# A two-layer graph network kernel: layer norm, one-hot scatter, sum lists and slab widths rearranged

### Which function is being tuned?

```python
def _sage_conv_max(x, src, dst, W_l, W_r, b, num_nodes):
    msgs = x[src]
    aggr = jax.ops.segment_max(msgs, dst, num_segments=num_nodes)
    aggr = jnp.where(jnp.isfinite(aggr), aggr, 0.0)
    out = aggr @ W_l + b + x @ W_r
    norm = jnp.linalg.norm(out, axis=-1, keepdims=True)
    return out / jnp.maximum(norm, EPS)
...
def _rgcn_layer(x, W, SW, b, src, dst, rel):
    xt = jnp.einsum('nd,rde->rne', x, W)
    msg = xt[rel, src]
    agg = jax.ops.segment_sum(msg, dst, num_segments=x.shape[0])
    return jax.nn.relu(agg + x @ SW + b)
...
h = jnp.maximum(_layernorm(x, axis=-1), 0.0)
x = x + _L0_gnn_ref(h, ...)   # two max layers, relu after each
h = jnp.maximum(_layernorm(x, axis=-1), 0.0)
x = x + _L1_gnn_ref(h, ...)   # two sum layers
```

### Which lines change?

The load of x, the first layer norm and the split of h move ahead of the flag: centering behind the first rank lookup, the rest behind the second. The one-hots wait field by field, in a new order of the fields. A scatter matmul takes 128 stationary and 102 moving columns instead of 68 and 57 or 64, with five windows to a PSUM bank and five banks to each of the ten groups. The sum tables are stored after the fourth slab load of max layer 0 and loaded back after the eighth; their lists are turned in that layer's tail. A slab is 3128 columns wide instead of 3200; the first two one-hot slabs are made by VectorE. In the sum layers all six gathers of a window stand ahead of the scatters of the window before.

```diff
@@ -1300,15 +1300,19 @@
+PARTS, PW, MOVING = 5, 5, 102
+SLOT_CHUNKS = 2 * GRP * PARTS
+HOT_ROWS = HI_ROWS + 2 * LPL
-HALF_N = NPAD // 2
+BANK_N = 391
+HALF_N = 4 * BANK_N
+NC = 2 * HALF_N
-WSPLIT = ((0, 7), (7, 6), (13, 6), (19, 6))
-FIELDS = ("lane", "tile", "b", "cell", "mhi", "mlo", "c", "key", "shi", "slo")
+FIELDS = ("mhi", "b", "cell", "mlo", "lane", "tile", "shi", "c", "slo", "key")
@@ -1343,7 +1346,7 @@
 def made_by_vector(k):
-    return k % 3 == 2
+    return k % 3 == 2 or k < 2
 def made_before(k, vector):
...
@@ -1580,16 +1587,21 @@
                     sp.dma_start(tile[a:z, :], d[a * K:z * K].rearrange("(p k) -> p k", k=K)).then_inc(edges_in, 16)
                 sp.dma_start(tile[P - 1:P, 0:TAIL], d[(P - 1) * K:EDGES].rearrange("(p k) -> p k", p=1)).then_inc(edges_in, 16)
             sp.dma_start(pk_d[P * K:PK_ROWS * PK_W].rearrange("(r c) -> r c", c=PK_W), pad_e[:, :]).then_inc(words_out, 16)
+            sp.wait_ge(x_pad, 1)
+            sp.dma_start(x0[:, 0:13, :], x_tiles[:, 0:13, :]).then_inc(x_in, 16)
+            sp.dma_start(x0[:, 13:FT, :], x_tiles[:, 13:FT, :]).then_inc(x_in, 16)
+            sp.dma_start(x0[0:rest_n, FT, :], x[FT * P:NODES, :]).then_inc(x_in, 16)
             sp.wait_ge(words_ready, 1)
             sp.dma_start(pk_d[0:P * K].rearrange("(p k) -> p k", k=K), typ_e[:, :]).then_inc(words_out, 16)
 
         def fast_sp(sp):
-            x_tiles = x[0:FT * P, :].rearrange("(i l) d -> l i d", l=P)
-            rest_n = NODES - FT * P
-            sp.dma_start(x0[:, 0:13, :], x_tiles[:, 0:13, :]).then_inc(x_in, 16)
-            sp.dma_start(x0[:, 13:FT, :], x_tiles[:, 13:FT, :]).then_inc(x_in, 16)
-            sp.wait_ge(x_pad, 1)
-            sp.dma_start(x0[0:rest_n, FT, :], x[FT * P:NODES, :]).then_inc(x_in, 16)
+            def store_table(t, tile):
+                sp.dma_start(table[t][0:FT * P, :].rearrange("(i l) d -> l i d", l=P), tile[:, 0:FT, :]).then_inc(table_out[t], 16)
+                sp.dma_start(table[t][FT * P:NODES, :], tile[0:rest_n, FT, :]).then_inc(table_out[t], 16)
+
+            sp.wait_ge(h_ready, 1)
+            store_table(0, h0)
+
             for tile, w in ((w_l[0], W_l1), (w_r[0], W_r1), (w_l[1], W_l2), (w_r[1], W_r2), (w_s[0], sl1), (w_s[1], sl2)):
                 sp.dma_start(tile[:, :], w).then_inc(weights_in, 16)
             for tile, b in ((b_max[0], sb1), (b_max[1], sb2)):
@@ -1618,16 +1623,24 @@
             sp.wait_ge(lists_clear, 3)
             sp.dma_start(lists[0:NW, :, :], left_d.rearrange("f w h l -> w f (h l)")).then_inc(lists_in, 16)
 
-            sp.wait_ge(scat_out, 8 * GRP)
-            sums = sum_st[0:HI_ROWS, :].rearrange("p (w c) -> p w c", c=2 * LPL)
-            sp.dma_start(lane_d.rearrange("w i c -> i w c"), sums[0:FT, :, 0:CAP]).then_inc(sums_out, 16)
-            sp.dma_start(key_d.rearrange("w i c -> i w c"), sums[FT:2 * FT, :, 0:CAP]).then_inc(sums_out, 16)
-            for f in range(3):
-                at = 2 * NT + LPH * f
-                sp.dma_start(left_s_d[f].rearrange("w h l -> h w l"), sums[at:at + LPH, :, CAP:CAP + LPL]).then_inc(sums_out, 16)
-            sp.wait_ge(sums_out, 80)
-            sp.dma_start(lists_s[0:NW, :, :], left_s_d.rearrange("f w h l -> w f (h l)")).then_inc(sums_in, 16)
-            sp.dma_start(keys_w[0:NW, :], key_d.rearrange("w i c -> w (i c)")).then_inc(sums_in, 16)
+            def store_sums():
+                sp.wait_ge(scat_out, SLOT_CHUNKS)
+                sums = sum_st[0:HI_ROWS, :].rearrange("p (w c) -> p w c", c=2 * LPL)
+                sp.dma_start(lane_d.rearrange("w i c -> i w c"), sums[0:FT, :, 0:CAP]).then_inc(sums_out, 16)
+                sp.dma_start(key_d.rearrange("w i c -> i w c"), sums[FT:2 * FT, :, 0:CAP]).then_inc(sums_out, 16)
+                for f in range(3):
+                    at = 2 * NT + LPH * f
+                    sp.dma_start(left_s_d[f].rearrange("w h l -> h w l"), sums[at:at + LPH, :, CAP:CAP + LPL]).then_inc(sums_out, 16)
+
+            def load_sum_lists():
+                sp.wait_ge(sums_out, 80)
+                sp.dma_start(lists_s[0:NW, :, :], left_s_d.rearrange("f w h l -> w f (h l)")).then_inc(sums_in, 16)
+                sp.dma_start(keys_w[0:NW, :], key_d.rearrange("w i c -> w (i c)")).then_inc(sums_in, 16)
+
+            def load_x2():
+                sp.wait_ge(pads_clear, 2)
+                sp.dma_start(x2[:, 0:FT, :], x_tiles[:, :, :]).then_inc(x2_in, 16)
+                sp.dma_start(x2[0:rest_n, FT, :], x[FT * P:NODES, :]).then_inc(x2_in, 16)
 
             def store_rows(l, g):
                 s = ring_use(l, g)[0]
@@ -1637,8 +1650,15 @@
 
             def max_layer(l):
                 stored = 0
+                if l == 0:
+                    sp.wait_ge(pads_clear, 1)
                 for k in range(SLABS):
                     kk = SLABS * l + k
+                    if l == 0 and k == VRING:
+                        store_sums()
+                    if l == 0 and k == 2 * VRING:
+                        load_sum_lists()
+                        load_x2()
                     if kk >= VRING:
                         old = kk - VRING
                         sp.wait_ge(hot_v if made_by_vector(old) else hot_a, hot_count(old))
...
@@ -1747,15 +1764,18 @@
                     in_offset=bass.IndirectOffsetOnAxis(ap=raw_no[:, g:g + 1], axis=0)).then_inc(raw_in, 16)
 
         def fast_pool(pool):
-            pool.memset(x0[:, FT, :], 0.0).then_inc(x_pad, 1)
             pool.wait_ge(field_out, len(FIELDS))
             pool.memset(lists[:, :, :], 0.0).then_inc(lists_clear, 1)
             pool.memset(lists_s[:, :, :], 0.0).then_inc(lists_clear, 1)
             pool.memset(keys_w[:, :], 0.0).then_inc(lists_clear, 1)
-            pool.wait_ge(prep_done, 1)
+            pool.wait_ge(scat_full, SLOT_CHUNKS - PARTS)
+            pool.memset(v_ring[:, :, NODES:NC], 0.0).then_inc(pads_clear, 1)
             pool.memset(x2[:, FT, :], 0.0).then_inc(pads_clear, 1)
-            pool.memset(v_ring[:, :, NODES:NPAD], 0.0).then_inc(pads_clear, 1)
+            pool.wait_ge(scat_full, SLOT_CHUNKS)
+            pool.wait_ge(hots_ready, 2 * GRP)
+            pool.memset(acc[:, NC:NPAD], 0.0).then_inc(pads_clear, 1)
             pool.wait_ge(zero_out, 16 * 6)
+            pool.wait_ge(list_ready, 2)
 
             def leftovers(l):
                 pool.wait_ge(table_out[l], 32)
...
+        def root(act, n, layer_norm):
+            act.wait_ge(sq_ready, n)
+            if layer_norm:
+                act.activation(st[:, 2, :], st[:, 1, :], ACT.Sqrt, bias=eps_c[:, :], scale=1.0 / D).then_inc(root_ready, 1)
+            else:
+                act.activation(st[:, 2, :], st[:, 1, :], ACT.Sqrt).then_inc(root_ready, 1)
+
+        def pre_act(act):
+            act.wait_ge(consts_ready, ALL_CONSTS)
+            root(act, 1, True)
+            act.wait_ge(h_ready, 1)
+            act.copy(h_parts[:, :, 0, :], h0).then_inc(part0, 1)
+            act.wait_ge(rest_ready, 1)
+            act.copy(h_parts[:, :, 1, :], rest0).then_inc(part1, 1)
 
         def fast_act(act):
             for f in range(len(FIELDS)):
...
             for sg in range(2 * GRP):
                 kind, g = sg // GRP, sg % GRP
-                for i, (v0, n) in enumerate(WSPLIT):
-                    at = 4 * sg + i
+                for i in range(PARTS):
+                    at = PARTS * sg + i
                     act.wait_ge(scat_full, at + 1)
-                    w0 = g * GW + v0
+                    w0 = g * GW + i * PW
+                    full = ps[0:HI_ROWS, at % 8, 0:PW * MOVING].rearrange("p (v c) -> p v c", c=MOVING)
                     if kind == 0:
-                        width = NB + LPL
-                        full = ps[0:HI_ROWS, 4 * (sg % 2) + i, 0:n * width].rearrange("p (v c) -> p v c", c=width)
-                        act.copy(V_st[:, w0:w0 + n, :], full[:, :, 0:NB])
-                        act.copy(left_st[:, w0:w0 + n, :], full[:, :, NB:width]).then_inc(scat_out, 1)
+                        b_at, lo_at = MOVING - NB - LPL, MOVING - LPL
+                        act.copy(V_st[:, w0:w0 + PW, :], full[:, :, b_at:lo_at])
+                        act.copy(left_st[:, w0:w0 + PW, :], full[:, :, lo_at:MOVING]).then_inc(scat_out, 1)
                     else:
-                        if at == 4 * GRP:
+                        if at == PARTS * GRP:
                             act.wait_ge(table_out[0], 32)
                         width = 2 * LPL
-                        act.copy(sum_st[0:HI_ROWS, w0 * width:(w0 + n) * width],
-                                 ps[0:HI_ROWS, 4 * (sg % 2) + i, 0:n * width]).then_inc(scat_out, 1)
+                        act.copy(sum_st[0:HI_ROWS, w0 * width:(w0 + PW) * width].rearrange("p (v c) -> p v c", c=width),
+                                 full[:, :, MOVING - width:MOVING]).then_inc(scat_out, 1)
 
             def max_layer(l):
                 for k in range(SLABS):
...
@@ -1930,30 +1962,32 @@
 
```

(166 more changed lines are left out.)

83 lines of the change are left out of this document (20 added, 63 removed).

### What did one profiled run look like?

How to read it: one execution, slowest core, us unless ns; L and a number is a source line. 1 busy time by engine, 2 the same in 40 slices (tenths; PEclk the granted TensorE clock), 3 DMA queues, 4 the chain that set the end, 5 groups by cost and what they waited for, 6 DMA issues and landing times.

```text
span 2255.9 us, 43982 instructions
## 1 busy us (share of the span) xinstructions
PE 1732.5 (77%) x17157; PEld 1195.5 (53%) x17157; DVE 1463.5 (65%) x4213; ACT 1091.1 (48%) x1767; POOL 923.7 (41%) x955
## 2 busy tenths in 40 slices
PE   0002699993888836888831899999998799999998
PEld 0001699992444423444421566666665566666666
DVE  2996877833999927999927555555554455555554
ACT  0003000004877706877601566666666566666665
POOL 4000000005777244777340555555552555555553
PEclk9997555556999967999966899999999899999999
DMA  1002000005777415777510533333321532333322
GB/s 46 0 0 71 1 1 12 1 4 193 263 258 255 170 48 194 247 263 252 174 45 22 191 109 95 108 108 94 108 84 31 190 110 93 110 101 101 108 86 61
DMA packets 99952, 248.76 MB, mean 110 GB/s; under 512 B 29610, under 2 KB 60168, under 8 KB 96986
## 3 DMA queue, kind: packets, MB, share of 16 engines
q1 hardware_dynamic: 62280, 169.38, 20.9%
q0 software_dynamic: 37456, 76.49, 12.6%
HBM read 212.08 MB, written 33.72 MB: 109 GB/s over the span
## 4 chain that ended last, share of the span: by engine, by line
PE 45%; issue 21%; DVE 19%; POOL 10%; DMA 3%; ACT 1%; SPq 1%; DVEq 0%; ACTq 0%; POOLq 0%
PE ps L2021 20%; PE ps L2007 13%; DVE acc L2329 8%; POOL ring L1770 7%; PE ps L2031 6%; PE ps L2044 4%; POOL ends L1777 2%; DVE ring L2312 1%; DVE run_f L2094 1%; PE ps L1971 1%; DMA rows<-ring 1%; DVE hot_ring L2298 1%; DVE add_f L2092 1%; POOL raw L1745 1%; DVE pick_f L2097 1%
## 5 line engine op out<-in xcount | busy, mean ns | idle before, releaser
L1887 ACT CAST R<-ps 128x384 bf16<-128x384 f32 x1500 | 621.6, 488 | 363.5 <-PE ps L2007 363.5
L1971 PE MATMUL ps<-hot_ring,h_parts 128*128 128x400 bf16 x2400 | 441.8, 335 | 94.2 <-DVE acc L2329 56.9
L2021 PE MATMUL ps<-M,R 128*128 128x200 bf16 x4500 | 474.0, 251 | 1.4 <-issue 1.4
L2021 PEld LDWEIGHTS ps<-M,R 128*128 128x128 bf16 x4500 | 358.4, 98 | 161.1 <-issue 155.2
L1770 POOL DMA_INDIRECT ring<-table,list_idx x352 | 346.4, 984 | 147.4 <-issue 106.9
L1787 POOL DMA_INDIRECT RL<-table,lidx_t x250 | 236.7, 947 | 415.4 <-PE ps L2031 359.9
L1971 PEld LDWEIGHTS ps<-hot_ring,h_parts 128*128 128x128 bf16 x2400 | 221.9, 98 | 314.2 <-issue 126.1
L2406 DVE COPY S<-ps 128x200 f32<-128x200 f32 x250 | 91.8, 367 | 445.2 <-PE ps L2031 445.2
L2007 PE MATMUL ps<-h_parts,hot 128*32 128x384 bf16 x6000 | 337.9, 332 | 44.4 <-issue 22.4
L2329 DVE TENSOR_TENSOR acc<-acc,ps 128x1600 f32<-128x1600 f32 x196 | 354.9, 1813 | 5.2 <-PE ps L1971 5.1
L1790 POOL DMA_INDIRECT RL<-table,lidx_t x250 | 266.6, 1066 | 77.3 <-issue 77.3
(11 more groups left out here) (255 smaller groups left out, 1167.4 us busy)
## 6 DMA issues: line engine op xcount, KB each, us to landing
v_ring<-V_d SPq DMA_DIRECT2D x100, 781.2 KB, 6.4
v<-lane_d SPq DMA_DIRECT2D x62, 768.0 KB, 4.2
rows<-ring SPq DMA_DIRECT2D x22, 1000.0 KB
RL<-table,lidx_t POOLq DMA_INDIRECT x500
ring<-table,list_idx POOLq DMA_INDIRECT x352
table<-h_parts SPq DMA_DIRECT2D x2, 2304.0 KB
table<-sum_st SPq DMA_DIRECT2D x1, 1536.0 KB
table<-h_m SPq DMA_DIRECT2D x1, 1536.0 KB
```

Of the source, the lines that this page charges most:

```text
L1887: act.copy(R[:, n % RRING, :], ps[:, n % GRING, 0:3 * D]).then_inc(r_ready, 1)
L1971: mm = pe.matmul(ps[:, 4 * half + n, 0:400], h_parts[:, i, part, :], hot_ring[:, kk % HRING, c:c + 400], start=(part == 0), stop=(part == 2))
L2021: mm = pe.matmul(ps[:, 6, 0:NKEYS], R[:, n % RRING, part * D:(part + 1) * D], M[:, ww % MRING, q, :], start=(q == 0 and part == 0), stop=F ...
```

### How long did it take before?

| stage, by the trace | us |
|---|---|
| edges loaded and ranked, flag written | 0 to 181 |
| wait of VectorE for x, until | 194.25 |
| layer norm and split of h on VectorE | 194.25 to 225.64 |
| one-hots and scatter matmuls | 225.7 to 503 |
| sum lists stored, loaded, turned | 504 to 525 |
| first slab matmul of max layer 0 | 543.4 |
| TensorE waits for the row ends of layer 0, 36.4 us, until | 832 |
| sum layers | 1249 to 2256 |

### What happened to the run time?

Run time went up by 0.65%.

The changed kernel took 2274.67 us in the median of six runs (2270.73 to 2279.93), the kernel before 2261.09 us in six runs beside it. The ratio is 1.0065, 95% interval 1.0049 to 1.0081: slower by 0.65%, where 2140 us was forecast. The profiled execution took 2273.99 us, its span is 2272.2 us.

What follows compares the result with a forecast made beforehand. The prediction took TensorE to set the scatter's pace before the change and VectorE to bound it after. An earlier first slab and narrower slabs gave 2261 - 115 - 6 = 2140 us, range 2115 to 2180.

Steps and rivals of the forecast that it cites:

- width did not set its pace: Scatter: more stationary and moving columns should at least not lengthen a matmul, 127 ns whether 57 or 64 columns move.
- 60 to 112 ns: Scatter: expected time of one matmul with the wider columns, instead of 127 ns.
- between 412 and 435 us: End of the scatter: VectorE's 207 us, then the last group's matmuls, 12 to 20 us.
- the bound of 207 us by VectorE: Scatter: VectorE sets the pace, with ten groups at about 19 us and 16 us of list work.
- near 428: First slab of the max layer: starts near 428 us instead of 543.4, 115 us earlier.
- with a higher clock likely: Scatter: TensorE's granted clock likely rises above 0.50, that is 1.2 GHz; no separate gain given.
- The way to be slower that it named: Scatter: 128 strided stationary columns make a matmul 240 ns, the scatter 480 us, kernel about 2400; slower had chance 0.05.
- The 33 us of the layer norm: Before the scatter: layer norm moved into two VectorE waits; first one-hots near 192 us instead of 225.7, 33 us gained.
- The 40 us between scatter and slabs: Scatter's stores to first slab matmul: 40 us almost vanish, with V_d loaded under the last group and sum lists moved.
- The narrower slabs: Max layers: 1564 columns instead of 1600 take 0.04 us off each of 200 accumulations, about 7 us, partly hidden.
- The sum layers, counted as nothing: Sum layers: the reordering counts as nothing, since TensorE is already busy there.

### Why was the prediction wrong?

**The main cause.** The kernel is 0.65% slower because its 2000 scatter matmuls move 102 columns instead of 57 or 64, and these columns lie 400 bytes apart. Each matmul went from 127 to 187 ns and the scatter from 258.5 to 374.8 us, all on the path to the end. With the old widths put back and everything else kept, the kernel took 2160.45 us, ratio 0.9536 to the kernel before. That one choice turned a gain of 4.6% into a loss. With only the stationary width put back and the 102 moving columns kept, it took 2266.3 us, so the loss is in the moving columns.

**The step that failed: "width did not set its pace".** The prediction read from the old trace that 57 and 64 moving columns gave the same 127 ns, concluded that more columns would not lengthen a matmul, and put 60 to 112 ns into the sum. The scatter was to end between 412 and 435 us and ended at 597.7. Equal pace at two widths only showed that something else was slower there, on the side of the 68 stationary columns, whose load takes 225 ns (median). The kernel before, the changed one and three variants of it with other widths give, all at a granted clock of 0.50:

| stationary | moving | ns a matmul |
|---|---|---|
| 68 | 57 or 64 | 127 |
| 68 | 102 | 182 to 184 |
| 128 | 57 | 107 |
| 128 | 64 | 120 |
| 128 | 102 | 187 |

With 128 stationary columns the pace follows the moving ones at (187 - 120) / 38 = 1.8 ns a column. The changed kernel widened both sides: 128 stationary columns removed the limit of 127 ns, and 102 moving ones set a higher one in the same edit. With 128 stationary and the old narrow moving columns the kernel took 2130.37 us (measured once), 144 us less than the changed one.

Even then the matmuls took 107 to 120 ns and the scatter 233 us, so the 60 ns at the lower end of the forecast and the bound of 207 us by VectorE were never reached. With the old widths on both sides the first slab matmul came at 481.9 us, where the forecast had it near 428. That kernel's 2160.45 us lies in the forecast range of 2115 to 2180 only because the sum layers gave 52 us that the forecast had not counted.

**Why a moving column costs 1.8 ns.** Extra matmuls of the same 128 x 102 shape whose columns lie side by side took 84 ns at the same granted clock of 0.50, beside 187 ns for the stepped ones. With only the moving columns side by side they took 83 ns. So the step of the moving operand makes the difference at that clock. The Trainium skill, SBUF — State Buffer, section Door 1: The DMA port swizzle, says that SBUF has lines of 16 bytes and that each access that crosses to a new one pays a penalty; a step of 400 bytes crosses at every column, and these runs agree with the rule, with 1.8 ns a column beside 84 / 102 = 0.8 ns. No run here tried a step between 2 and 400 bytes, so the line's size is not tested.

**The forecast "with a higher clock likely" failed twice.** The granted clock stayed at 0.50, that is 1.2 GHz, through all 375 us, although TensorE was busy without a gap. And it would not have mattered: where extra matmuls with all their columns side by side stood ahead of the real ones and the granted clock was 1.00, the extra ones took 45 ns instead of 84, but the stepped ones behind them still 187. The prediction added to a wrong pace a gain that this operand did not take.

**The way to be slower that it named had the wrong mechanism.** The prediction allowed for a kernel at 2400 us, because 128 stationary columns would cost in proportion to 68. Nearly doubling them made the matmul faster (127 to 107 or 120 ns). The slower kernel came by the other operand, whose width the prediction had dismissed.

**The 33 us of the layer norm were 22.5.** The prediction moved the layer norm's 31 us of work into two waits of VectorE, of 6.3 and 21.3 us, and expected it to overfill them by 4 us. It overfilled them by 15. VectorE's operations now run beside the 16 gathers that GpSimd issues, and each of the four whole-width operations with two inputs stretches one gather to 3.6 to 3.9 us, where one takes 0.94 otherwise. Timeline of the changed kernel:

```profile
29.48 3.48 DVE L2119 TENSOR_TENSOR hots<-hots 128x3200 f32<-128x3200 f32 x1
29.84 3.93 POOL L1762 DMA_INDIRECT raw<-pk_d,raw_no  x1 [7.66 <-DVE raw_no L2197]
33.00 3.49 DVE L2120 TENSOR_REDUCE st<-hots 128x25 f32<-128x3200 f32 x1
34.08 0.95 POOL L1762 DMA_INDIRECT raw<-pk_d,raw_no  x1 [0.30 <-issue]
...
38.56 3.49 DVE L2123 SCALAR_TENSOR_TENSOR sum_st<-hots,st 128x3200 f32<-128x3200 f32 x1
39.08 3.78 POOL L1762 DMA_INDIRECT raw<-pk_d,raw_no  x1 [0.30 <-issue]
```

The operations at 29.48, 38.56, 45.04 and 51.46 us add 3.0, 2.8, 2.8 and 2.7 us; a reduction of the same length, at 33.00, adds nothing. These 11.3 us and a start 4.0 us later delay the gathered edge data, from which VectorE goes on ranking, from 46.9 to 62.3 us, 15.3 us. The Trainium skill, SBUF — State Buffer, section Who interferes with whom, says that a VectorE instruction with two SBUF inputs contends with a GpSimd instruction that reads SBUF and that a reduction never does; the trace agrees in both.

**The 40 us between scatter and slabs vanished as forecast.** The prediction loaded the slabs' tables under the last group and moved the sum lists to the tail of the first max layer. The first slab matmul comes 0.5 us behind the last scatter matmul instead of 40.1. Turning the sum lists in the tail cost nothing that shows: TensorE still waited 32.7 us there for the row ends.

**The narrower slabs gave nothing that shows.** The prediction took 6 us off for slabs of 3128 columns instead of 3200. An accumulation did go from 1.81 to 1.78 us in the mean, but from the first slab to the first gather of the sum layers the kernel takes 720.0 us instead of 706.8. Most of these 13 us need not come from the change: with only the sum layers' order changed, which leaves this stretch as it was, it took 717.2 us in the profile (544.2 to 1261.4), 10.4 more. The layer that does stand apart is the first. From its first slab matmul to its last it takes 258.4 us, 252.0 in the kernel before and 251.6 in that other run, and 5.4 of the 6.4 us are lost by the sixth slab, which starts 29.6 us behind the first instead of 24.2. There the stores of the sum tables hold the queue of SyncE, so the fifth slab's data is asked for only at 608.4 us and ScalarE waits 7.4 us for it. VectorE also waits 12.5 us in all for gathered rows, before 0.9. Timeline of the changed kernel at its fifth slab, with the waits in brackets:

```profile
608.43 3.94 SPq L1665 DMA_DIRECT2D v_ring<-V_d  x4
...
615.23 2.90 ACT L1887 ACTIVATE dist<-v_ring,minus_lane 128x3128 bf16<-128x3128 bf16 x1 [7.37 <-DMA v_ring<-V_d]
```

What an undelayed queue would give back was not tried.

**The sum layers, counted as nothing, gave 52 us.** The prediction counted the new order of the sum layers as nothing because TensorE is already busy there. The same order put into the kernel before gave 2212.27 us, ratio 0.9767. One window takes 3.26 us instead of 3.48, for the same matmuls. TensorE now turns from gathers to scatters once in a window and not twice, and the waits of its weight loads for ScalarE's evictions, 27.7 us in all, are gone; how much each gives was not separated. In the changed kernel the sum layers take 954.0 us instead of 1005.7, which hid almost half of the scatter's loss.

### What carries over to other kernels?

Before widening a matmul, ask what each operand costs by itself: equal pace at two widths means only that the other operand, or something else, is slower, and the next step in width can cross it. By these runs, moving columns that lie 400 bytes apart should be as few as possible, or be laid side by side if the engine that writes them can do it at no cost; that was not tried here. A dense engine is no proof that its order is tight: compare the length of one period with the sum of its parts before writing a reorder down as nothing.

### What did the runs show of the hardware?

- Moving columns 400 bytes apart took 1.8 ns each, and a matmul of 102 took 187 ns at a granted clock of 0.50 and at 1.00 alike; with both operands' columns side by side the same shape took 84 ns at 0.50 and 45 ns at 1.00.
- Stepped stationary columns with moving ones side by side took 83 ns at 0.50 and 63 ns at 1.00.
- 128 stationary columns, 400 bytes apart, loaded in 149 ns (median) and 68 in 225 ns, beside 57 or 64 moving columns at a granted clock of 0.50.
- TensorE, busy without a gap for 375 us with stepped columns, kept a granted clock of 0.50; with blocks of 40 matmuls among them whose columns all lie side by side it was 0.83 to 0.84 in most stretches of 30 us, and with blocks whose stationary columns were stepped 0.61 to 0.67.
- Two-input operations of VectorE, 3.49 us each, held the issue of a GpSimd indirect gather to 3.6 to 3.9 us, where 0.94 is usual; a reduction of the same length didn't.
